# A graph network kernel: flags widened in PSUM, weights finished by head with logarithm and exponential, mask moved and own parts added in PSUM

**Trace summary.** One profiled execution on the slowest core, in us unless ns is written; L12 is line 12 of the kernel. 1 busy time (PEld: TensorE's weight loads), 2 busy tenths in 40 slices (PEclk: granted clock), 3 DMA queues, 4 the chain that ended last, 5 costly groups with the idle time before them and its releaser, 6 DMA issues. The chain is left out here.

```text
span 6995.3 us, 108993 instructions
## 1 busy us (share of the span) xinstructions
PE 5115.0 (73%) x20523; PEld 2933.0 (42%) x20523; DVE 4204.5 (60%) x11543; ACT 2409.5 (34%) x5720; POOL 4690.9 (67%) x4342
## 2 busy tenths in 40 slices
PE   1655565565549888977773999788299977756998
PEld 1443444444425555544441444444144433322443
DVE  2444444444436656555558887333688867778998
ACT  0222222222223333334441222455222247742443
POOL 1777777777757777767761777777177777732666
PEclk8888888878879999989996999999699989977999
DMA  7444444444436667759982665888256669944665
GB/s 203 97 98 103 97 97 97 96 97 104 97 102 206 199 194 194 192 153 291 299 273 70 178 191 176 263 279 287 84 172 187 195 203 294 292 162 114 175 182 149
DMA packets 841567, 1214.26 MB, mean 174 GB/s; under 512 B 180826, under 2 KB 382528, under 8 KB 840153
## 3 DMA queue, kind: packets, MB, share of 16 engines
q1 hardware_dynamic: 516927, 677.56, 32.1%
q0 software_dynamic: 181984, 248.06, 17.1%
q10 hardware_dynamic: 142560, 287.61, 10.9%
HBM read 702.24 MB, written 558.34 MB: 180 GB/s over the span
## 5 line engine op out<-in xcount | busy, mean ns | idle before, releaser
L1759 POOL DMA_INDIRECT src_rows_g<-x_rows,gidx_g x1176 | 1216.2, 1034 | 414.8 <-issue 351.3
L2263 POOL DMA_INDIRECT x_rows<-rows_n,sidx_n x784 | 897.7, 1145 | 574.0 <-ACT node_scores L2345 331.6
L2296 PE MATMUL p_sum_n<-scaled_n,gat_f 128*128 128x512 f32 x2352 | 1082.3, 603 | 0.0
L768 POOL DMA_INDIRECT sums_out<-rev_rows,ridx x392 | 641.0, 1635 | 233.6 <-issue 142.4
L2384 DVE TENSOR_TENSOR scaled_n<-difference_n,p_wide_n 128x512 f32<-128x512 f32 x1176 | 727.6, 680 | 42.5 <-DMA difference_n<-differences 36.8
L2263 POOL DMA_INDIRECT out<-normal_n,sidx_n x392 | 385.3, 983 | 399.8 <-ACT normal_n L1642 302.1
L2296 PEld LDWEIGHTS p_sum_n<-scaled_n,gat_f 128*128 128x128 f32 x2352 | 433.0, 191 | 517.9 <-issue 511.0
L1954 DVE TENSOR_TENSOR difference_g<-dst_t_g,p_src_g 128x512 f32<-128x512 f32 x294 | 202.1, 687 | 630.9 <-DMA differences<-difference_g 595.4
L969 DVE TENSOR_TENSOR hidden<-hid,b_edge 128x256 f32<-128x256 f32 x392 | 166.4, 425 | 674.8 <-PE hid L861 674.8
L2335 ACT ACTIVATE new_t_n<-sums_t_n,bias_cols 128x512 f32<-128x512 f32 x294 | 212.1, 721 | 999.8 <-DVE sums_t_n L2412 998.9
L757 POOL DMA_INDIRECT x_src<-in_x,gidx x392 | 390.5, 996 | 192.8 <-issue 122.0
(11 more groups left out here) (345 smaller groups left out, 10805.7 us busy)
## 6 DMA issues: line engine op xcount, KB each, us to landing
alone_in_g<-x_first_t SPq DMA_DIRECT2D x294, 256.0 KB
differences<-difference_g ACTq DMA_DIRECT2D x294, 256.0 KB
difference_n<-differences SPq DMA_DIRECT2D x294, 256.0 KB
x_rows<-alone_rows_g ACTq DMA_DIRECT2D x196, 272.0 KB
hidden_before_t<-hid_cols SPq DMA_DIRECT2D x98, 512.0 KB
hidden_before<-hidden_before_t SPq DMA_DIRECT2D x98, 512.0 KB
own_parts<-own_part_g ACTq DMA_DIRECT2D x196, 256.0 KB
ends_t_n<-own_parts SPq DMA_DIRECT2D x196, 256.0 KB
```

What stands on the lines that cost most here:

```text
L768: pool.indirect_dma_start(sums_out[:, :], bass.IndirectOffsetOnAxis(ap=ridx[:, half, k:k + 1], axis=0), rev_rows[:, half, k, :], None, com ...
L1759: pool.indirect_dma_start(rows[:, slot, c, :], None, x_rows[:, :], bass.IndirectOffsetOnAxis(ap=gidx[:, slot, c:c + 1], axis=0)).then_inc( ...
L2263: pool.indirect_dma_start(table[:, :], bass.IndirectOffsetOnAxis(ap=sidx[:, slot, c:c + 1], axis=0), normal[:, slot, c, :] if last else ro ...
L2296: mm = nc.tensor.matmul(p_sum[place][:, :], s.gat_f[:, layer, h * D:(h + 1) * D], scaled[:, place, h, :], start=h == 0 and not last, stop= ...
```

**Timings so far.**

| what | before |
| --- | --- |
| time, median of 3 runs | 7010.24 us |
| the profiled execution's own time | 6996.98 us |
| its span | 6995.3 us |
| TensorE matmuls busy | 5115.0 us (73%) |
| VectorE busy | 4204.5 us (60%) |
| ScalarE busy | 2409.5 us (34%) |
| GpSimd busy | 4690.9 us (67%) |
| DMA, mean over the span | 174 GB/s |
| mean granted TensorE clock | 0.901 |

**Reference program.**

```python
def gat_conv(x, src, dst, W_l, a_src, a_dst, b_l):
    n = x.shape[0]
    h = (x @ W_l).reshape(n, H, -1)
    alpha_s = (h * a_src).sum(-1)
    alpha_d = (h * a_dst).sum(-1)
    e = jax.nn.leaky_relu(alpha_s[src] + alpha_d[dst], NEG_SLOPE)
    m = jax.ops.segment_max(e, dst, num_segments=n)
    ex = jnp.exp(e - m[dst])
    den = jax.ops.segment_sum(ex, dst, num_segments=n)
    alpha = ex / den[dst]
    msg = alpha[:, :, None] * h[src]
    out = jax.ops.segment_sum(msg, dst, num_segments=n)
    return out.mean(axis=1) + b_l
...
for i in range(L):
    y = gat_conv(x, src, dst, W[i], att_src[i], att_dst[i], bias[i])
    x = y + y @ skip_W[i] + skip_b[i]
    if i != L - 1:
        x = jax.nn.relu(x)
```

**Modification.** It has three parts. In the gather phase the scan reads the widened flags where TensorE left them in PSUM. The copy of them that ScalarE made into SBUF is gone in layers 1 and 2; in layer 0, where the mask still needs it, it is moved to the end of ScalarE's step and has two buffers for four. TensorE widens the next block's flags at the end of its step, once the scan of this block is done. In `attention_weights` the exponentials are taken one head at a time, and the division by the sum is replaced by the exponential of the score less the logarithm of four times the sum; sums, logarithms, exponentials and pieces go head by head. In `weigh_nodes` of layers 0 and 1 the mask of a block stands behind the four scaled products of a later block where it stood ahead of them, and the own part is added in place in PSUM, from where the scan reads, without the buffer `joined`.

```diff
         goes_row = sb("goes_row", [1, RING, BLOCK + 1], BF16)
-        goes = sb("goes", [P, RING, BLOCK + 1], BF16)
+        goes = sb("goes", [P, 2, BLOCK], BF16) if first else None
 ...
                                      ).then_inc(q.goes_ready, 1)
 
                 def step(j, slot):
                     if is_block(j, 0):
                         widen_goes(0, 0)
 ...
                         if begun(j - 1):
                                          start=True, stop=True).then_inc(q.own_ready, 1)
                     if live(j - layer - 1):
                         turn(j - layer - 1, (slot + layer + 1) % 2)
+                    if live(j) and live(j + 1):
+                        widen_goes(j + 1, (slot + 1) % RING)
 
 ...
-                    nc.scalar.copy(goes[:, slot, 1:BLOCK + 1], p_goes[:, :]).then_inc(q.goes_kept, 1)
+                    if begun(n - 2):
+                        act.wait_ge(q.masked, n - 1)
+                    nc.scalar.copy(goes[:, slot % 2, :], p_goes[:, :]).then_inc(q.goes_kept, 1)
 
                 def step(j, slot):
-                    if is_block(j, 0):
+                    if first and is_block(j, 0):
                         keep_goes(0, 0)
-                    if live(j) and live(j + 1):
-                        keep_goes(j + 1, (slot + 1) % RING)
                     if live(j - 2):
                         n, place = j - 2, slot % 2
                         act.wait_ge(q.subtracted, n + 1)
                                        ).then_inc(q.alone_copied, 1)
                     if live(j - lag):
                         store_alone(j - lag, (slot + lag) % 2)
+                    if first and live(j) and live(j + 1):
+                        keep_goes(j + 1, (slot + 1) % RING)
 
 ...
-                        dve.wait_ge(q.goes_kept, j + 1)
+                        dve.wait_ge(q.goes_kept if first else q.goes_ready, j + 1)
 ...
-                            v.scalar_tensor_tensor(ends_t[:, two, :], goes[:, slot, 1:BLOCK + 1], 1.0, p_node[:, :],
+                            v.scalar_tensor_tensor(ends_t[:, two, :], goes[:, two, :], 1.0, p_node[:, :],
                                                    ALU.subtract, ALU.mult).then_inc(q.masked, 1)
 ...
-                        v.tensor_tensor_scan(dst_t[:, two, ::-1], goes[:, slot, BLOCK:0:-1], ends_t[:, at, ::-1],
+                        v.tensor_tensor_scan(dst_t[:, two, ::-1], p_goes[:, ::-1], ends_t[:, at, ::-1],
                                              dst_t[:, 1 - two, 0:1] if begun(j - 1) else 0.0, ALU.mult, ALU.add
                                              ).then_inc(q.spread, 1)
 ...
-                act.wait_ge(q.shifted, 2)
-                nc.scalar.activation(edge[:, :, :], edge[:, :, :], ACT.Exp).then_inc(q.exped, 1)
-                nc.scalar.activation(own[:, :, :], own[:, :, :], ACT.Exp).then_inc(q.exped, 1)
+                for h in range(HEADS):
+                    act.wait_ge(q.shifted, h + 1)
+                    nc.scalar.activation(theirs[:, h, :], edge[:, h, :], ACT.Exp).then_inc(q.exped, 1)
+                act.wait_ge(q.shifted, HEADS + 1)
+                nc.scalar.activation(own[:, :, :], own[:, :, :], ACT.Exp).then_inc(q.own_exped, 1)
+                for h in range(HEADS):
+                    act.wait_ge(q.summed, h + 1)
+                    nc.scalar.activation(behind[:, h, :], top[:, h, :], ACT.Ln, scale=float(HEADS)).then_inc(q.logged, 1)
+                for h in range(HEADS):
+                    act.wait_ge(q.scaled_down, h + 1)
+                    nc.scalar.activation(top[:, h, :], edge[:, h, :], ACT.Exp).then_inc(q.pieces_left, 1)
                 for n in range(PIECES):
-                    act.wait_ge(q.pieces_left, n + 1)
-                    nc.scalar.copy(pieces[:, :, n, :], (top, ahead, behind)[n][:, :, :]).then_inc(q.pieces_cut, 1)
+                    for h in range(HEADS):
+                        act.wait_ge(q.pieces_left, HEADS * n + h + 1)
+                        nc.scalar.copy(pieces[:, h, n, :], (top, ahead, behind)[n][:, h, :]).then_inc(q.pieces_cut, 1)
 
             @block.sync
             def _(sp):
-                sp.wait_ge(q.pieces_cut, PIECES)
+                sp.wait_ge(q.pieces_cut, PIECES * HEADS)
                 sp.dma_start(pieces_table.rearrange("(b h n) i -> b (h n i)", h=HEADS, n=PIECES),
                              pieces.rearrange("q h n i -> q (h n i)")).then_inc(q.stored, 16)
                 sp.wait_ge(q.stored, 16)
 ...
                     for h in range(HEADS):
+                        if op == ALU.add:
+                            dve.wait_ge(q.exped, h + 1)
 ...
-                steps.then(v.scalar_tensor_tensor(own[:, :, :], own[:, :, :], -1.0, top[:, :, :], ALU.mult, ALU.subtract))
-                steps.then(v.tensor_tensor(edge[:, :, :], edge[:, :, :], top[:, :, :], ALU.subtract))
-                steps.wait()
-                dve.sem_inc(q.shifted, 2)
-                dve.wait_ge(q.exped, 1)
-                both_ways(2, edge, ALU.add)
-                dve.wait_ge(q.exped, 2)
-                steps.then(v.tensor_tensor(top[:, :, :], top[:, :, :], own[:, :, :], ALU.add))
-                steps.wait()
-                steps.then(v.reciprocal(top[:, :, :], top[:, :, :]))
-                steps.wait()
-                steps.then(v.scalar_tensor_tensor(top[:, :, :], edge[:, :, :], 1.0 / HEADS, top[:, :, :], ALU.mult,
-                                                  ALU.mult))
-                steps.wait()
-                dve.sem_inc(q.pieces_left, 1)
+                for h in range(HEADS):
+                    v.tensor_tensor(edge[:, h, :], edge[:, h, :], top[:, h, :], ALU.subtract).then_inc(q.shifted, 1)
+                v.scalar_tensor_tensor(own[:, :, :], own[:, :, :], -1.0, top[:, :, :], ALU.mult, ALU.subtract
+                                       ).then_inc(q.shifted, 1)
+                dve.wait_ge(q.shifted, HEADS + 1)
+                both_ways(2, theirs, ALU.add)
+                dve.wait_ge(q.own_exped, 1)
+                for h in range(HEADS):
+                    v.tensor_tensor(top[:, h, :], top[:, h, :], own[:, h, :], ALU.add).then_inc(q.summed, 1)
+                for h in range(HEADS):
+                    dve.wait_ge(q.logged, h + 1)
+                    v.tensor_tensor(edge[:, h, :], edge[:, h, :], behind[:, h, :], ALU.subtract).then_inc(q.scaled_down, 1)
+                dve.wait_ge(q.scaled_down, HEADS)
                 for n, (left, rest) in enumerate(((top, ahead), (ahead, behind))):
-                    dve.wait_ge(q.pieces_cut, n + 1)
-                    steps.then(v.tensor_tensor(rest[:, :, :], left[:, :, :], pieces[:, :, n, :], ALU.subtract))
-                    steps.wait()
-                    dve.sem_inc(q.pieces_left, 1)
+                    for h in range(HEADS):
+                        dve.wait_ge(q.pieces_cut, HEADS * n + h + 1)
+                        v.tensor_tensor(rest[:, h, :], left[:, h, :], pieces[:, h, n, :], ALU.subtract
+                                        ).then_inc(q.pieces_left, 1)
 
 
 ...
         sums_t = sb("sums_t", [P, 2, BLOCK])
 ...
+                        pe.wait_ge(q.scanned, n - 1)
                     if last:
 ...
-                                               ALU.subtract, ALU.mult).then_inc(q.masked, 1)
                     if live(j):
                         landed(dve, diff_loaded, j, ring, 1)
 ...
+                        n, place = j - 2, (ring - 2) % RING
+                        dve.wait_ge(q.biased, n + 1)
+                        v.scalar_tensor_tensor(ends_next[:, place, :], goes[:, place, 1:BLOCK + 1], 1.0, new_t[:, slot, :],
+                                               ALU.subtract, ALU.mult).then_inc(q.masked, 1)
                     if last and live(j - 3):
                         n, place = j - 3, 1 - slot
                         dve.wait_ge(q.turned, n + 1)
 ...
                             landed(dve, nodes_loaded, n, (ring - 1) % RING, 1)
-                            if begun(n - 2):
-                                dve.wait_ge(q.scanned, n - 1)
-                            v.tensor_tensor(joined[:, place, :], ends_t[:, (ring - 1) % RING, :], p_sum[place][:, :], ALU.add
+                            v.tensor_tensor(p_sum[place][:, :], ends_t[:, (ring - 1) % RING, :], p_sum[place][:, :], ALU.add
                                             ).then_inc(q.joined, 1)
                             dve.wait_ge(q.joined, n + 1)
 ...
                         v.tensor_tensor_scan(sums_t[:, place, :], goes[:, (ring - 1) % RING, 0:BLOCK],
-                                             p_sum[place][:, :] if last else joined[:, place, :],
+                                             p_sum[place][:, :],
                                              sums_t[:, 1 - place, BLOCK - 1:BLOCK] if begun(n - 1) else 0.0, ALU.mult,
                                              ALU.add).then_inc(q.scanned, 1)
 
```

(29 more changed lines are left out.)

**After the run.** New time over old: 0.9838, so faster.

The changed kernel took 6892.62 us, the median of 4 runs (6891.69 to 6908.98), against 7004.97 us for the kernel before (median of 4 runs). The ratio is 0.9838, with a 95% interval of 0.9821 to 0.9855. The profiled span went from 6995.3 to 6890.0 us, 105.3 us less.

What follows compares the result with a forecast made beforehand. It took TensorE to cap the weighing, serial work the attention phase, and GpSimd with a possible DMA limit the gather: 7010 - 56 - 42 - 40 = 6872 us, between 6805 and 6945 us.

Steps and rivals of the forecast that it cites:

- The third term of the sum: Gather phases: scan reading PSUM shortens some transfers; 40 us taken, allowing for a DMA limit and layer 0's later copy.
- The weighing: Layers 0 and 1: moving the mask removes a VectorE wait; 28 us a layer, 56 us in all.
- VectorE's wait ahead of the mask goes: Weighing of layers 0 and 1: moving the mask removes VectorE's 148 us wait for ScalarE in the two layers.
- TensorE's list caps the gain: Weighing of layers 0 and 1: TensorE, busy 557 of 590 us, limits VectorE's gain to at most 33 us a layer.
- the scan reading PSUM shortens GpSimd's scatters enough to keep up: Weighing of layers 0 and 1: scatters fall from 1145 to about 1060 ns, 5.4 us a block.
- GpSimd at 5.8 of 6.0 us: Weighing before the change: scatters of 1145 ns plus about 0.3 us issue each take 5.8 us of a 6.0 us block.
- The attention phase: Serial attention phases: reciprocal and its product go, waits shrink by heads; 14 us a layer, 42 us in all.
- about 6 us for the logarithm, the exponential and their tables: Attention phase: cost of the logarithm, second exponential and their tables, some 6 us, within the 14 us a layer.
- a possible limit of DMA: Gather: DMA busy 0.88 at 285 GB/s might limit it; with this and layer 0's later copy, 40 us was taken.
- the 90 us that it had named for a gather without a DMA limit: Gather: shorter GpSimd transfers would give 0.3 us a block, 90 us, if DMA set no limit.
- The way to a slower kernel: Single flags bank and layer 0's later copy lengthen each gather block 0.8 us, 235 us in all, 7150 us; slower chance 0.03.

**Why the prediction was right, and which term of it failed.**

The time was forecast as 6872 us, between 6805 and 6945 us, and the measured 6892.62 us lies 20.6 us above the forecast: 112 us were saved where 138 were expected. The main cause of the gain is two limits lifted in the weighing at once (57.6 us) and a division and whole-tile waits gone from the serial attention phases (51.2 us). The third term of the sum, the gather's 40 us, did not come: that step failed. The total came out near the forecast because the other two terms brought 11 us more than forecast and the gather 38 us less.

**The weighing: 56 us expected, 57.6 us measured.** The forecast was that VectorE's wait ahead of the mask goes, that TensorE's list caps the gain, and that the scan reading PSUM shortens GpSimd's scatters enough to keep up. All three show. The mask's wait in the first weighing is 1.5 us, TensorE is busy 541 of 550 us and waits 2.7, and the scatters take 1072 ns (1145 before; about 1060 forecast). With one of four head products left out of the changed kernel, the two weighings fell by another 57.8 us, so TensorE is what holds them now. That both parts of the change are needed is shown too: with the mask moved and the sum still made in SBUF the two weighings took 1186.7 us, with the sum in PSUM and the mask in its old place 1177.1 us, before 1181.3 us, and with both 1123.7 us. This interplay is the main cause of the measured gain in the weighing: a loop of VectorE's scan, ScalarE's bias, and VectorE's mask and products stood at 5.8 us a block, and GpSimd's four scatters at the same 5.8. The forecast had GpSimd at 5.8 of 6.0 us and saw room where there was none; since the change lifted both limits at once, the term still came out.

The mechanism behind the scatters is that one that starts while VectorE reads two operands in SBUF gets longer: in the changed kernel the one that starts under the mask takes 1.36 us, the others 0.98. Over the whole run of the kernel before, all 384 scatters that start under the scan or the mask are longer (1357 and 1270 ns) and none of the other 400 is (983 or 984 ns). With mask and scan both of that kind the mean was 1145 ns, with the mask alone 1072, and 983 in the last layer, which has no mask and reads its sum in PSUM. Where GpSimd waits so that only 12 of 784 scatters start under the mask, as with the mask in its old place and the sum in PSUM, the mean is 987 ns. The Trainium skill names such a contention (GPSIMD Engine Reference, Specifications): GpSimd shares its SBUF interfaces with VectorE, and instructions with two SBUF inputs collide with it. The trace agrees, by these numbers.

**The attention phase: 42 us expected, 51.2 us measured.** The direction and the parts were right, the size was 3 us a layer too small. Keeping the division costs 11.0 us a phase over the logarithm and the second exponential; the other 6.1 us are put down to working by head, which no run tested alone. The forecast charged about 6 us for the logarithm, the exponential and their tables; the stretch that took the place of the division and its product lasts 4.9 us on VectorE, 2.37 us of it waiting, and one of the two table loads of 1.28 us runs under VectorE's scans and costs nothing. The Trainium skill (ScalarE: Activation LUTs, What ACT_TABLE_LOAD costs) states about 1283 ns for such a load, and the trace has 1.28 us.

**The gather: 40 us expected, 1.5 us measured.** This is the step that failed. The forecast took GpSimd's transfers for the limit, at 5.3 us of the 5.5 us of a block, and cut the gain for a possible limit of DMA. The transfers did become shorter, 943 ns for 1034, but GpSimd's idle time ahead of them grew from 414.8 to 515.2 us, so that 107 us less work became 100 us more waiting. Before the change that idle time was only 21 us above the 393.5 us of GpSimd's own issue and the starts of the phases, so here too two limits stood at nearly the same pace. What held the changed gather was a wait for landing: with two buffers for the differences and for the own parts, VectorE and ScalarE wait for the store of two blocks before, and ScalarE issues the next stores only behind that wait in its list. In gather 1 VectorE's wait for these stores was 292.5 of 500 us before and 293.1 of 500 us after. The profile of before had this wait, but the forecast's sum has no term for it; it allowed only for a busy DMA (0.88 and 285 GB/s). The throughput of DMA was not the limit: with four store buffers at the same traffic the changed kernel takes 6734.71 us, where the kernel before took 6983.49 us beside it, its gathers fall from 1714.5 to 1572.6 us, and DMA runs at 315 GB/s. With the same four buffers in the kernel before, the gathers only fall from 1716.0 to 1697.8 us, since there GpSimd's longer transfers hold them: it then waits for nothing but its issue, at 5.47 us a block against 5.00 in the changed kernel. So the forecast's mechanism was real, worth 125 us between the two kernels with four buffers, more than the 90 us that it had named for a gather without a DMA limit, and was hidden almost in full by the second limit. The buffers of the differences and of the own parts were not tested apart; in gather 2, which stores no own parts, those of the differences alone gave 54.4 us.

**The way to a slower kernel** in the forecast had the single bank of flags and layer 0's later copy make each gather block 0.8 us longer. The waits appeared: in a window of 500 us of gather 0 VectorE waits 171.2 us for the copy where it had waited 208.6 us for stores, of which 54.3 us are left. So gather 0 is 2.7 us longer and not 78 us; the new wait took the place of an old one.

**What to carry to other kernels.**

When two limits stand at the same pace, each change alone reads as worthless, and a sum of single effects misleads: test the pair, or take the partner away before a change is judged. An engine without any wait in the profile can still be stretched by a neighbour, so look at how the mean duration of one instruction moves between stages that differ in that neighbour. A wait for a store's landing with two buffers can be a question of depth and not of bandwidth, as it was here at 0.88 busy, and a run with four buffers tells which.

**What the runs showed of the hardware that was not expected.**

The 16 DMA engines, which looked nearly full at 0.88 to 0.93 busy and 285 to 294 GB/s, carried the same kind of traffic at 0.98 and 321 GB/s in gather 0 of the changed kernel with four store buffers. The window of it:

```profile
3150.00:3600.00 450.00, 378.29 (x1856) 233.41 (x1855) 257.95 (x530) 222.70 (x442) 337.74 (x358) 1.00 0.98 321
```

The mean duration of a scatter is not a property of the scatter: the same transfers took 1145, 1159, 1072, 1005 and 987 ns in five kernels, as more or fewer of them started under a VectorE instruction with two SBUF operands. How much longer one gets is set by what is left of that instruction when it starts: in the kernel before, the 192 scatters that started under the scan were longer by what was left of it less 0.18 to 0.19 us, the 192 under the mask by what was left less 0.12 to 0.13 us. So such a scatter behaves as if it stood still until the VectorE instruction is over. A division of 512 columns took 3.35 us, and of 2048 columns 12.95 us, where VectorE's products of the same sizes took 0.69 and 2.29 us.
